# Third stage of a deformable convolution: when TensorE transposes the fourth tile of a tap

## The diff under test

The transposes of a tap are split. The first three tiles are transposed as before, ahead of the products of the tap before it, and they wait for three tiles to be sampled. The fourth tile is transposed behind the first quarter (`oc` 0) of those products, and only then is `transposed` counted. For the last two blocks, of three and two tiles, the last tile is moved in the same way. Nothing is changed on the other engines, and the number of matmuls and transposes stays the same.

```diff
--- before.py
+++ after.py
@@ -1183,38 +1183,44 @@
                 return begin_units, lambda: position(dve, step, after=5, first=2)
 
             def on_tensor(pe):
-                def transpose(it, r):
-                    pe.wait_ge(sampled, units_to(it, r, tiles_of(r) - 1))
-                    if exists(it, r - 1):
+                def transpose(it, r, first, end):
+                    if first == 0 and exists(it, r - 1):
                         pe.wait_ge(lo_ready, taps_to(it, r - 1))
-                    for i in range(tiles_of(r)):
+                    if first < end:
+                        pe.wait_ge(sampled, units_to(it, r, end - 1))
+                    for i in range(first, end):
                         for kt in range(KT2):
                             last = nc.tensor.transpose(psum_val[:, kt, i * P:(i + 1) * P],
                                                        val(r, i)[:, kt * P:(kt + 1) * P], ident[:, :])
-                    last.then_inc(transposed, 1)
-
-                def multiply(it, r):
+                    if first < end == tiles_of(r):
+                        last.then_inc(transposed, 1)
+
+                def multiply(it, r, oc):
                     n, k = tiles_of(r) * P, r % TAPS
-                    pe.wait_ge(lo_ready, taps_to(it, r))
+                    if oc == 0:
+                        pe.wait_ge(lo_ready, taps_to(it, r))
+                    if k == 0 and exists(it, r - 1):
+                        pe.wait_ge(evacuated, (super_of(it, r) - 1) * KT1 + oc + 1)
+                    for kt in range(KT2):
+                        w = k * KT2 + kt
+                        for a, b in ((w2_hi, val_hi), (w2_hi, val_lo), (w2_lo, val_hi)):
+                            last = nc.tensor.matmul(
+                                psum_acc[:, oc, 0:n], a[:, w, oc * P:(oc + 1) * P], b[:, r % 2, kt, 0:n],
+                                start=(w == 0 and a is w2_hi and b is val_hi),
+                                stop=(w == SLABS - 1 and a is w2_lo))
+                    last.then_inc(multiplied, 1)
+
+                def step(it, r):
+                    held = tiles_of(r) - 1
+                    if exists(it, r):
+                        transpose(it, r, 0, held)
                     for oc in range(KT1):
-                        if k == 0 and exists(it, r - 1):
-                            pe.wait_ge(evacuated, (super_of(it, r) - 1) * KT1 + oc + 1)
-                        for kt in range(KT2):
-                            w = k * KT2 + kt
-                            for a, b in ((w2_hi, val_hi), (w2_hi, val_lo), (w2_lo, val_hi)):
-                                last = nc.tensor.matmul(
-                                    psum_acc[:, oc, 0:n], a[:, w, oc * P:(oc + 1) * P], b[:, r % 2, kt, 0:n],
-                                    start=(w == 0 and a is w2_hi and b is val_hi),
-                                    stop=(w == SLABS - 1 and a is w2_lo))
-                        last.then_inc(multiplied, 1)
-
-                def step(it, r):
-                    if exists(it, r):
-                        transpose(it, r)
-                    if exists(it, r - 1):
-                        multiply(it, r - 1)
-
-                return lambda: transpose(0, 0), lambda: position(pe, step, after=1, first=1)
+                        if exists(it, r - 1):
+                            multiply(it, r - 1, oc)
+                        if oc == 0 and exists(it, r):
+                            transpose(it, r, held, held + 1)
+
+                return lambda: transpose(0, 0, 0, GROUP_TILES), lambda: position(pe, step, after=1, first=1)
 
             return on_sync, on_gpsimd, on_tensor, on_scalar, on_vector
```

## The computation

```python
h = _bn_lrelu(_dcnv2(x, w_off1, b_off1, w1, b1, 1, 0), g1, bb1, m1, v1)   # 512 -> 256 channels, 1x1
h = _bn_lrelu(_dcnv2(h, w_off2, b_off2, w2, b2, 3, 1), g2, bb2, m2, v2)   # 256 -> 512 channels, 3x3
return x + h

def _dcnv2(x, w_off, b_off, w, b, k, pad):
    om = conv(x, w_off, pad) + b_off            # offsets oy, ox and a mask, for each of the k*k taps
    val = _bilinear(x, oy + base_y, ox + base_x) * sigmoid(mask)
    return einsum('ncphw,ocp->nohw', val, w) + b
```

## The kernel as it stood

| | before |
|---|---|
| median of 3 runs | 3200.22 us (3197.94 to 3201.01) |
| profiled execution, its own time | 3203.28 us |
| its span in the profile | 3201.5 us |
| granted TensorE clock, mean | 0.984 of full |
| TensorE busy with matmuls | 3035.6 us, 95% |
| VectorE busy | 2771.6 us, 87% |
| ScalarE busy | 2501.8 us, 78% |
| GpSimd busy | 1683.6 us, 53% |
| chain of waits, by engine | PE 71%, DVE 18%, issue 6%, ACT 3% |

### Its profile

How to read it: one execution, slowest core, us unless ns; L and a number is a source line. 1 busy time by engine, 2 the same in 40 slices (tenths; PEclk the granted TensorE clock), 3 DMA queues, 4 the chain that set the end, 5 groups by cost and what they waited for, 6 DMA issues and landing times.

```text
span 3201.5 us, 53593 instructions
## 1 busy us (share of the span) xinstructions
PE 3035.6 (95%) x15660; PEld 2469.2 (77%) x15660; DVE 2771.6 (87%) x4851; ACT 2501.8 (78%) x4737; POOL 1683.6 (53%) x1701
## 2 busy tenths in 40 slices
PE   6997888869999999999999999999999999999998
PEld 5997444438888888888888888888888888888888
DVE  6545989969999999999998998999999989989987
ACT  3565777768888888888888888888888888888886
POOL 0000444436666656656666666566566666666652
PEclk9999999989999999999999999999999999999999
DMA  9999999989999999999999999999999999999994
GB/s 313 307 340 304 370 369 374 390 306 397 374 354 356 370 350 361 362 350 369 356 355 371 352 356 370 351 364 361 348 372 353 354 373 350 358 368 350 365 348 175
DMA packets 455894, 1125.96 MB, mean 352 GB/s; under 512 B 42716, under 2 KB 201564, under 8 KB 455696
## 3 DMA queue, kind: packets, MB, share of 16 engines
q0 software_dynamic: 244672, 891.09, 74.8%
q1 hardware_dynamic: 122960, 145.46, 13.4%
q10 hardware_dynamic: 88192, 88.61, 8.0%
HBM read 987.98 MB, written 137.04 MB: 351 GB/s over the span
## 4 chain that ended last, share of the span: by engine, by line
PE 71%; DVE 18%; issue 6%; ACT 3%; DMA 1%; ACTq 1%; DVEq 0%; POOL 0%; SPq 0%; POOLq 0%
PE psum_t L1205 51%; PE psum_t L1192 10%; PE psum_t L363 5%; DVE arena L1126 4%; PE psum_t L675 3%; DVE z_sb L1148 3%; DVE val_first L1134 2%; DVE val_lo L1141 2%; DVE arena L813 2%; ACT val_hi L1090 1%; DVE arena L837 1%; DVE arena L829 1%; ACTq L270 1%; DVE arena L846 1%; PE psum_t L660 1%
## 5 line engine op out<-in xcount | busy, mean ns | idle before, releaser
L1063 POOL DMA_INDIRECT arena<-table,plan_in x1521 | 1517.5, 998 | 977.8 <-DVE arena L1134 417.6
L1205 PE MATMUL psum_t<-val_hi,w_hi 128*128 128x512 f32 (+2 forms) x3096 | 1239.8, 400 | 0.4 <-ACT z_sb L1099 0.4
L1205 PE MATMUL psum_t<-val_hi,w_lo 128*128 128x512 f32 (+2 forms) x3096 | 1199.1, 387 | 0.0
L1205 PE MATMUL psum_t<-val_lo,w_hi 128*128 128x512 f32 (+2 forms) x3096 | 1196.2, 386 | 0.0
L1076 ACT ACTIVATE psum_t<-arena,plan_in 128x512 f32<-128x512 f32 x1521 | 1044.4, 687 | 160.9 <-DVE arena L1126 146.2
L1126 DVE SCALAR_TENSOR_TENSOR arena<-arena,plan_in,psum_t 128x512 f32<-128x512 f32 x1521 | 1127.5, 741 | 24.4 <-ACT psum_t L1076 24.1
L1205 PEld LDWEIGHTS psum_t<-val_hi,w_hi 128*128 128x128 f32 x3096 | 582.5, 188 | 130.0 <-ACT z_sb L1099 29.1
L1205 PEld LDWEIGHTS psum_t<-val_hi,w_lo 128*128 128x128 f32 x3096 | 581.5, 188 | 121.0
L1141 DVE TENSOR_TENSOR val_lo<-psum_t,val_hi 128x1024 fp32r<-128x1024 f32 (+2 forms) x387 | 466.1, 1204 | 227.1 <-ACT val_hi L1090 227.0
L1205 PEld LDWEIGHTS psum_t<-val_lo,w_hi 128*128 128x128 f32 x3096 | 583.6, 189 | 102.4
L1090 ACT ACTIVATE val_hi<-psum_t 128x1024 fp32r<-128x1024 f32 (+2 forms) x387 | 390.3, 1008 | 279.7 <-PE psum_t L1192 276.1
(11 more groups left out here) (91 smaller groups left out, 2457.5 us busy)
## 6 DMA issues: line engine op xcount, KB each, us to landing
table<-arena ACTq DMA_DIRECT2D x52, 896.0 KB, 8.2
arena<-x SPq DMA_DIRECT2D x90, 512.0 KB, 8.6
table<-arena ACTq DMA_DIRECT2D x52, 768.0 KB, 9.3
out<-arena SPq DMA_DIRECT2D x136, 256.0 KB, 4.6
arena<-x SPq DMA_DIRECT2D x70, 384.0 KB, 6.6
arena<-table,plan_in POOLq DMA_INDIRECT x1521, 6.6
arena<-w POOLq DMA_DIRECT2D x2, 2304.0 KB, 12.8
plan_in<-plan SPq DMA_DIRECT2D x41, 90.0 KB, 5.4
```

Of the source, the lines that this page charges most:

```text
L1063: nc.gpsimd.indirect_dma_start(landing(r, i)[:, :], None, rows, bass.IndirectOffsetOnAxis(ap=row.bitcast(u32), axis=0))\
L1205: last = nc.tensor.matmul(psum_acc[:, oc, 0:n], a[:, w, oc * P:(oc + 1) * P], b[:, r % 2, kt, 0:n], start=(w == 0 and a is w2_hi and b is ...
```

## A guess before measuring

The prediction took TensorE to set the third stage's pace. Per block, 0.78 us gained against about 1.4 us paid made 26 us net; with 4 us for switches, 30 us slower: 3230 us, range 3205 to 3252 us.

## On the chip

Change in run time: +1.0%.

| | before | after |
|---|---|---|
| median | 3200.31 us (6 runs) | 3232.67 us (6 runs, 3227.59 to 3237.96) |
| ratio to before | | 1.0102, 95% interval 1.0089 to 1.0115 |
| profiled execution, its own time; its span | 3203.28; 3201.5 us | 3232.71; 3230.9 us |
| granted TensorE clock, mean | 0.984 | 0.986 |
| from one block's first evacuation to the next block's, mean of 32 or 33 blocks | 58.62 us | 59.43 us |

The kernel became 32.4 us slower. The last line is taken from ScalarE's timelines: 1934.36 us for 33 blocks before, 1901.86 us for 32 blocks after. A block is 0.81 us longer, and 42 x 0.81 = 34 us covers the whole difference. The clock is the same.

The account below looks back on a forecast made before the run.

Parts of the forecast that it names:

- The gain: Third stage, once per block: the transposes' 0.78 us wait for the fourth sampled tile goes, at most 33 us.
- The price: At the block's change, later rounding delays evacuations: TensorE waits 1.25 us plus 0 to 0.3 us, about 1.4 us per block.
- The switch: In every tap, one more switch between transposes and products costs some 0.01 us, 4 us over 387 taps.
- Nothing hangs on the later rounding in the other taps: In most taps, ScalarE's rounding, 1.4 us later, and the subtraction still end before the next transposes, so no cost.
- The way to the other side: ScalarE's lead keeps evacuations on time and the fourth tile's wait goes: 3167 us; faster by over 0.2% had chance 0.10.

## Looking back

### Why the kernel became slower, and how far the prediction saw it

**The main cause.** The kernel is 32.4 us slower (3200.31 to 3232.67 us) because the signal that a tap is transposed comes behind six products, about 1.4 us later, and at a block's change ScalarE does the rounding that waits for it ahead of the evacuations that the new block's products wait for. A block's second tap grew from 6.82 to 8.42 us. With this alone (the transposes split in the first and second tap of each block and nowhere else) the kernel took 3272.08 us; with the split kept everywhere but there it took 3171.68 us, where the kernel before took 3198.2 us beside both. The order on ScalarE is what the wait hangs on: with the third quarter's evacuation moved ahead of the rounding, TensorE no longer waited at the third quarter but at the fourth, whose evacuation was still behind it.

**The gain: right in kind, too small.** The prediction took away the wait for the fourth tile, 0.78 us per block, 33 us. The wait went, but it was worth more. The profile's 0.78 us of idle time counts from the end of the product before, which is recorded 0.39 us long, while products start every 0.23 us. From start to start (2018.82 to 2019.99), TensorE stood 1.17 - 0.23 = 0.94 us. With VectorE's leaky ReLU left out of the kernel before, the wait went too, and a block was 57.63 instead of 58.62 us long, 0.99 us less; the 0.05 us beyond the 0.94 us are in the fourth tap itself, 6.40 us long behind the wait (2019.99 to 2026.39) and about 6.34 us without it. That kernel took 3161.38 us, 37 us less than the 3198.75 us of the kernel before beside it.

**The price: right in kind, too small.** The prediction named the evacuation of the third quarter and put 1.25 us more of waiting there, plus 0 to 0.3 us at the first quarter, about 1.4 us in all. Measured are 1.60 us in the block's second tap. Ahead of the third quarter TensorE stood 2009.63 - 2009.31 - 0.23 = 0.09 us before and 2025.06 - 2023.35 - 0.23 = 1.48 us after (of which the profile prints 1.32 us as idle), so 1.39 us more. The prediction let ScalarE's rounding and the second quarter's products begin together; in the trace the products began at 2022.12 and the rounding at 2022.40, so 0.28 us less of it was covered. The first quarter waits for its evacuation about 0.2 us (its products begin 0.79 us after the first six transposes, in the next tap 0.58 us), inside the range given for it.

**The switch: mis-sized.** One more change between transposes and products was put at 0.01 us per tap, 4 us in all, an estimate that no row worked out. In the two kernels without the leaky ReLU, the chain of waits has seven unsplit taps in a row of 6.351 us each (44.46 us), and five split ones of 6.378 us each (31.89 us). That is 0.027 us per tap, about 10 us over 387, and it falls on every tap.

**The sum.** 0.99 us gained, 1.60 us lost and the eight other taps at 0.027 us, 0.22 us, make 0.83 us per block; measured are 0.81 us. The prediction's 0.6 us per block and its 4 us gave 30 us for the measured 32.4 us. The mechanism was right, but that the total came so near is in part luck: the gain and the price were each 0.2 us per block too small, 8 us over the kernel, and these two errors cancelled.

**Nothing hangs on the later rounding in the other taps: right for the time, with about 0.2 us to spare at one place.** With the leaky ReLU left out of the changed kernel too, so that VectorE had 2.4 us less to do per block, it took 3231.63 us, the same as with it. So VectorE doesn't set the changed kernel's time. But its third-tap subtraction ends only 0.24 us ahead of the transposes that wait for it, and when ScalarE evacuated the third quarter ahead of the rounding, the kernel was no faster (3236.89 us): the wait went to the fourth quarter and, for 0.45 us, to the third tap's subtraction on VectorE. The prediction didn't see this second path. With the split kept only in the other seven taps, the late rounding of a block's last tap also reached the next block's second tap, which was 0.16 us longer than in the kernel before.

**The way to the other side** (enough lead on ScalarE, 3167 us) didn't occur. ScalarE has no lead at the block's change: it waited 0.38 us for the transposes of the second tap, and began the evacuation directly behind the two operations that follow the rounding.

**What the busy times would have told.** TensorE's matmuls were busy 3035.6 us before and 3043.3 us after, with the same work. The Trainium skill says in "Perfetto Trace Analysis", section "Identifying the Most-Contended Engine", that matmul busy time is no good measure of the distance to the roofline, since pipelined instructions look smaller in the trace. The trace agrees: the busy time rose by 7.7 us while TensorE stood idle longer. The waits and the starts of the instructions tell more.

### What to carry to other kernels

When an instruction is put off to hide one wait, follow the signal that it gives through the fixed order of the engine that takes it: what stands behind that wait in the queue is late too, and at a stage's or a block's change it may be what the first engine needs next. Split such work only where both neighbours can bear it; here the splits in seven of nine taps gained 26.5 us together, 16 us of them already with the fourth tap's split alone, and those in the two taps at the block's change cost 74 us. A lag of a nearly saturated engine isn't gone when one tap hides it; it comes up in the next tap unless that hides it too.

### What the runs showed of the hardware

Idle time in front of a matmul, as the profile prints it, is less than the time lost, by the difference of a product's recorded length and its spacing (0.39 and 0.23 us): 0.78 us printed were 0.94 us lost, 1.32 us were 1.48 us. The spacing of 128x512 products on float32r data at a granted clock of 1.00, the 2.4 GHz level, was 0.227 us in full flow (24 products, 5.46 us). The Trainium skill gives, in "TensorE: Matmul & The Clock Gate", section "Back-to-back issue gap", 131 ns for a sustained stream with 512 columns and about 216 ns for an isolated gap; the measured 227 ns is near the second, and the measurement decides.

A 128x128 float32 transpose with its own weight load took about 0.11 us (eight in 0.87 us), and breaking a group of eight into six and two cost 0.027 us.
